# TensorE and ScalarE take ready products, and the first residual, ahead of the group norm's mean and variance

## What was changed

The order of instructions on TensorE and on ScalarE and the order of the PSUM tiles are changed. No instruction is added or taken away, and VectorE, GpSimd and the DMA queue keep their order.

```diff
--- before.py
+++ after.py
@@ -66,8 +66,8 @@
 def order_of_tiles():
 
     first = [("G", c) for c in range(4)]
-    light = [("N1", 0), ("N1", 1), ("M", 0), ("N1", 2), ("M", 1), ("N1", 3), ("M", 2), ("M", 3),
-             ("R", 0), ("R", 1), ("Y", 0), ("R", 2), ("Y", 1), ("R", 3), ("Y", 2), ("Y", 3)]
+    light = [("N1", 0), ("N1", 1), ("N1", 2), ("N1", 3), ("R", 0), ("M", 0), ("M", 1), ("R", 1), ("M", 2), ("M", 3),
+             ("Y", 0), ("R", 2), ("Y", 1), ("R", 3), ("Y", 2), ("Y", 3)]
     middle = [("N", 0), ("N", 1), ("D", 0), ("N", 2), ("D", 1), ("N", 3), ("D", 2), ("D", 3),
               ("H", 0), ("H", 1), ("H", 2), ("H", 3)]
     heavy = [("G", 0), ("G", 1), ("Z", 0), ("Z", 1), ("X", 0), ("Z", 2), ("X", 1), ("Z", 3), ("X", 2), ("G", 2),
@@ -687,21 +687,27 @@
                 gram(0, c)
             for t in range(EIGHTHS + 2):
                 f, g, h = t - 1, t - 2, t + 1
-                if h < EIGHTHS:
-                    mean(2 * h)
-                    variance(2 * h)
                 if 0 <= f < EIGHTHS:
                     times("N1", 2, f, 0)
                     times("N1", 2, f, 1)
+                if h < EIGHTHS:
+                    mean(2 * h)
+                if 0 <= f < EIGHTHS:
+                    times("N1", 2, f, 2)
+                    times("N1", 2, f, 3)
+                if g >= 0:
+                    residual(g, 0)
+                if h < EIGHTHS:
+                    variance(2 * h)
+                if 0 <= f < EIGHTHS:
                     gram2(f, 0)
-                    times("N1", 2, f, 2)
                     gram2(f, 1)
-                    times("N1", 2, f, 3)
+                if g >= 0:
+                    residual(g, 1)
+                if 0 <= f < EIGHTHS:
                     gram2(f, 2)
                     gram2(f, 3)
                 if g >= 0:
-                    residual(g, 0)
-                    residual(g, 1)
                     refined(g, 0)
                     column_sums("R", g, 0)
                     residual(g, 2)
@@ -714,14 +720,17 @@
                     column_sums("R", g, 3)
                     total("R", g)
 
-                if h < EIGHTHS:
-                    mean(2 * h + 1)
-                    variance(2 * h + 1)
                 if t < EIGHTHS:
                     times("N", 1, t, 0)
                     times("N", 1, t, 1)
+                if h < EIGHTHS:
+                    mean(2 * h + 1)
+                if t < EIGHTHS:
                     schur(t, 0)
                     times("N", 1, t, 2)
+                if h < EIGHTHS:
+                    variance(2 * h + 1)
+                if t < EIGHTHS:
                     schur(t, 1)
                     times("N", 1, t, 3)
                     schur(t, 2)
@@ -952,32 +961,37 @@
                 gram(0, c)
             for t in range(EIGHTHS + 2):
                 f, g, h = t - 1, t - 2, t + 1
+                if 0 <= f < EIGHTHS:
+                    for c in range(4):
+                        second_product(f, c)
                 if h < EIGHTHS:
                     deviation(2 * h)
+                if g >= 0:
+                    residual(g, 0)
                 if 0 <= f < EIGHTHS:
-                    second_product(f, 0)
-                    second_product(f, 1)
                     gram2(f, 0)
-                    second_product(f, 2)
                     gram2(f, 1)
-                    second_product(f, 3)
+                if g >= 0:
+                    residual(g, 1)
+                if 0 <= f < EIGHTHS:
                     gram2(f, 2)
                     gram2(f, 3)
                 if g >= 0:
-                    for c in range(4):
-                        residual(g, c)
+                    residual(g, 2)
+                    residual(g, 3)
                     keep_sums("R", g)
                 if t < EIGHTHS:
                     roots(1, t)
                     factor_rows(1, t)
 
-                if h < EIGHTHS:
-                    deviation(2 * h + 1)
                 if t < EIGHTHS:
                     first_product(t, 0)
                     first_product(t, 1)
                     schur(t, 0)
                     first_product(t, 2)
+                if h < EIGHTHS:
+                    deviation(2 * h + 1)
+                if t < EIGHTHS:
                     schur(t, 1)
                     first_product(t, 3)
                     schur(t, 2)
```

## The program it belongs to

```python
def _L0_conv_ref(W):
    W_eps = W + EPS * I
    alpha = 2.0 / (_fro(W_eps) + 1e-08)
    X = alpha * jnp.swapaxes(W_eps, -2, -1)
    for _ in range(NUM_ITERS):
        X = X @ (2.0 * I - W_eps @ X)
    residual = jnp.sqrt(jnp.sum((I - W_eps @ X) ** 2, axis=(-2, -1)))
    invalid = ~jnp.isfinite(X).all(axis=(-2, -1)) | ~jnp.isfinite(residual) | (residual > 1.0)
    X = jax.lax.cond(invalid.any(), lambda x: jnp.where(invalid[..., None, None], jnp.linalg.pinv(W_eps), x), lambda x: x, X)
    return X
...
x = x + _L0_conv_ref(_gn(x))
```

## The kernel as it stood

| | before |
|---|---|
| median of 3 runs, us | 2679.61 (2677.4 to 2686.99) |
| the profiled execution, us | 2681.2 |
| its span, us | 2679.5 |
| granted TensorE clock | 0.774 |
| busy VectorE (DVE), us | 1835.4 (68%) |
| busy TensorE (PE), us | 1615.1 (60%) |
| busy GpSimd (POOL), us | 871.3 (33%) |
| busy ScalarE (ACT), us | 403.1 (15%) |

### Its profile

How to read it: one execution, slowest core, us unless ns; L and a number is a source line. 1 busy time by engine, 2 the same in 40 slices (tenths; PEclk the granted TensorE clock), 3 DMA queues, 4 the chain that set the end, 5 groups by cost and what they waited for, 6 DMA issues and landing times.

```text
span 2679.5 us, 114895 instructions
## 1 busy us (share of the span) xinstructions
PE 1615.1 (60%) x52114; PEld 1464.9 (55%) x52114; DVE 1835.4 (68%) x4225; ACT 403.1 (15%) x569; POOL 871.3 (33%) x1580
## 2 busy tenths in 40 slices
PE   2074374485557457555745855646063699868992
PEld 2064364475446346554734755545053698758982
DVE  2867977687787868778786877881714766666663
ACT  0021121112112211311221131221030000000000
POOL 0423554444444444444444444451510000000000
PEclk9587686778778767877777787777585799978996
DMA  4212212313241231314123121301211000000000
GB/s 117 58 35 81 49 36 65 62 40 65 56 75 35 66 60 42 67 50 81 36 65 62 39 51 29 57 3 27 40 22 34 0 0 0 0 6 0 0 0 4
DMA packets 280126, 108.41 MB, mean 40 GB/s; under 512 B 275584, under 2 KB 275584, under 8 KB 275584
## 3 DMA queue, kind: packets, MB, share of 16 engines
q1 hardware_dynamic: 279680, 101.62, 18.0%
HBM read 67.76 MB, written 33.82 MB: 38 GB/s over the span
## 4 chain that ended last, share of the span: by engine, by line
PE 49%; DVE 25%; issue 16%; POOL 6%; ACT 2%; DMA 1%; SPq 1%; DVEq 0%; POOLq 0%; ACTq 0%
PE pair L550 28%; PE pair L776 12%; DVE hold L1151 4%; DVE tt L1149 4%; POOL ll L490 2%; POOL tp L488 2%; DVE dn L1145 2%; PE pair L783 2%; PE pair L784 2%; PE pair L602 2%; DVE stats L1071 1%; DVE hold L1132 1%; PE sums L665 1%; DVE rec L1143 1%; DVE tt L1176 1%
## 5 line engine op out<-in xcount | busy, mean ns | idle before, releaser
L488 POOL TENSOR_TENSOR tp<-dn,ll 128x31 f32<-128x31 f32 (+15 forms) x744 | 363.2, 488 | 830.9 <-DVE dn L1145 803.0
L490 POOL TENSOR_TENSOR ll<-ll,tp 128x31 f32<-128x31 f32 (+15 forms) x744 | 400.4, 538 | 58.3
L1151 DVE TENSOR_TENSOR hold<-hold,tt 128x961 f32<-128x961 f32 (+30 forms) x744 | 384.1, 516 | 25.7
L1149 DVE TENSOR_TENSOR tt<-hold,dn 128x961 f32<-128x961 f32 (+30 forms) x744 | 378.2, 508 | 25.6
L550 PE MATMUL pair<-vv,factor_t 32*32 32x96 f32 (+1 forms) x4096 | 154.1, 312 | 127.7 <-DVE factor_t L1174 95.4
L550 PE MATMUL pair<-vv,gg 32*32 32x64 f32 x8192 | 172.0, 249 | 67.6 <-issue 67.4
L550 PE MATMUL pair<-rows 32*32 32x64 f32 x8192 | 156.9, 239 | 89.8 <-issue 78.4
L550 PEld LDWEIGHTS pair<-vv,factor_t 32*32 32x32 f32 x4096 | 137.4, 146 | 133.7 <-DVE factor_t L1174 95.8
L550 PEld LDWEIGHTS pair<-vv,gg 32*32 32x32 f32 x8192 | 157.2, 128 | 96.9 <-issue 96.9
L550 PE MATMUL pair<-vv 32*32 32x64 f32 (+1 forms) x8192 | 170.6, 234 | 54.3 <-issue 46.3
L550 PEld LDWEIGHTS pair<-rows 32*32 32x32 f32 x8192 | 145.4, 122 | 98.4 <-issue 86.7
(11 more groups left out here) (191 smaller groups left out, 2559.5 us busy)
## 6 DMA issues: line engine op xcount, KB each, us to landing
rows<-normed SPq DMA_DIRECT2D x256, 128.0 KB, 3.3
gx<-x_dram SPq DMA_DIRECT2D x16, 1024.0 KB, 5.2
normed<-gx SPq DMA_DIRECT2D x16, 1024.0 KB, 4.5
xq<-x_dram SPq DMA_DIRECT2D x128, 128.0 KB, 3.7
out_dram<-xq SPq DMA_DIRECT2D x128, 128.0 KB, 3.0
corner<-normed SPq DMA_DIRECT2D x24, 16.0 KB, 1.9
xg<-x_dram SPq DMA_DIRECT2D x16, 16.0 KB, 1.9
out_dram<-answer SPq DMA_DIRECT2D x16, 16.0 KB, 1.7
```

The source lines that it names most:

```text
L488: link(nc.gpsimd.tensor_tensor(area, dn[:, k, k + 1:H].unsqueeze(2).broadcast_to([P, n, m]), ll[:, k, 0:m].unsqueeze(1).broadcast_to([P, n ...
L490: link(nc.gpsimd.tensor_tensor(ll[:, k + 1:H, 0:m], ll[:, k + 1:H, 0:m], area, ALU.subtract))
L1149: link(nc.vector.tensor_tensor(area, row.unsqueeze(2).broadcast_to([P, n, n]), down.unsqueeze(1).broadcast_to([P, n, n]), ALU.mult))
L1151: link(nc.vector.tensor_tensor(rest, rest, area, ALU.subtract))
```

## Measured

The edit saved 4.5% of the run time.

The changed kernel took 2564.28 us as the median of four runs, one of them disturbed (its clock was 0.24, at 6,123 us) and left out of the ratio; the other three took 2560.83 to 2566.62 us. The kernel before took 2678.51 us. The ratio is 0.9551, 95% interval 0.9528 to 0.9575: 4.5% faster.

What follows compares the result with a forecast made beforehand. VectorE's three factorisations were taken to pace the loop over eighths, up to about 2,025 us. The terms 2680 - 90 - 40 + 20 gave 2570 us, or 2550 if the first slot's wait went wholly; 2555 us was taken, range 2500 to 2625.

Steps and rivals of the forecast that it cites:

- The wait for the mean: TensorE, in front of the mean: 263.4 us in 16 pairs of matmuls, 16.5 us each, with products ready behind it.
- VectorE's waits for the residuals: First slot: 113.8 us over 24 waits should mostly go; 15 us for six eighths, 90 us, was counted.
- the last residual: First slot: residual 3 may still be about 4 us late after the change.
- the products and residuals 0 and 1 together: First slot: with second products and residuals 0 and 1 done ahead, VectorE's 113.8 us of waits should mostly go.
- VectorE's waiting for ScalarE's root: Second slot: the lead lets ScalarE reach the root sooner; 40 us of 55.0 us in 7 waits counted as won.
- the 96.6 us of waiting for `xh`: VectorE's 96.6 us for xh follow the third factor's own products and stay.
- The 20 us: Variance behind four products and a residual: normalisation may stall 1 to 2 us, sixteen times, about 20 us.
- the way in which the change might have lost: Late mean and variance cost VectorE 10 us in each of 16 normalisations, 160 us, about 2710 us; chance of slower 0.06.
- 15 us lower: First slot: its wait may go wholly, giving 2550 us in place of 2570 us; 2555 us was taken.

## Looking back

### Why the prediction was right, and which of its steps missed

**The cause.** TensorE's matmuls run in the order in which the kernel has them. Before, products and residuals stood behind the group norm's mean, which TensorE waited for during 263.4 us, and behind its variance, another 84.5 us. After, these waits are 28.5 and 17.1 us, TensorE's results come sooner, and VectorE, which paces the loop, waits about 118 us less: for TensorE itself, and for ScalarE, which reads what TensorE makes. The kernel took 0.9551 (0.9528 to 0.9575) of the time before, with the same work and nearly the same clock (0.774 and 0.777). The forecast of 2555 us with 2500 to 2625 us held the measured 2564.28 us. The Trainium skill, "TensorE: Matmul & The Clock Gate", section "Step-by-step: what each phase is for", says that "The MATMULs themselves stay in program order". The trace agrees. Before, the first product started within 0.1 us of the last of the variance's matmuls (917.37 + 0.59 us, then 917.89 us), although its factor was ready at 904.86 us (VectorE, then TensorE):

```profile
903.61 1.25 DVE L1174 STREAM_TRANSPOSE factor_t<-ll 128x1024 f32<-128x1024 f32 x1
```

```profile
917.89 5.35 PE L550 MATMUL pair<-vv,factor_t 32*32 32x96 f32 x128
```

**The wait for the mean: less of it could be won than the forecast said.** It spoke of 16.5 us in each pair of matmuls "with products ready behind it". In the step shown the mean came at 909.34 us after 14.54 us of waiting, and the factor was ready at 904.86, so the products were ready for the last 4.5 us of that wait, and for the 7.45 us in front of the variance. In total 181 us of the 302 us that left the mean and the variance came back as waiting for the factor (101.6 to 282.3 us), and 27.5 us as waiting for VectorE's transposes (25.4 to 52.9 us).

**First slot: right mechanism, too large by about 27 us.** The forecast was that VectorE's waits for the residuals, 113.8 us, give back 90 us. With the first slot alone changed the kernel took 0.9759 of the time, 65 us less. In the whole change that wait line fell from 113.8 to 51.3 us, by 62.5 us. The term that was mis-sized is the last residual, put at 4 us late in a step. VectorE takes each eighth of the maps in four chunks, and can refill `gg` for a chunk once its residual is done. Over the six steps its waits in front of the first three chunks fell from 74.1 to 6.1 us, but in front of the fourth chunk they rose from 39.7 to 45.2 us, which is 7.5 us in a step. The profile names a DMA of rows for 37.5 us of it, in five waits, and that DMA stands in the queue behind a store and another load. But with the load issued ahead of both, the line waited 43.9 us for TensorE and the ratio was 0.9552, so the residual was hardly any earlier than the rows.

**First slot: both halves of the reordering are needed.** The forecast took the products and residuals 0 and 1 together, and that is what the runs bear out. With the products alone ahead of mean and variance the kernel took 0.9949 (0.9932 to 0.9966): the lead went into 104.3 us of waiting for VectorE's transposes, 25.4 us before, and the residuals behind them started 1.7 us sooner in one step. With the residuals alone moved between the Gram products it took 0.9928 (0.9911 to 0.9944): TensorE, still late from the mean (257.5 us of waiting), made VectorE wait 41.0 us for the Gram products. Together they are worth 2.4%, twice the sum of the two. Between the Gram products TensorE has time for a residual only if its lead lets them start on time, and the lead is kept only if a residual fills their waits.

**Second slot: the size was too small, and one step was wrong.** In the second slot of a step mean and variance went behind ready products too. Of the 55.0 us of VectorE's waiting for ScalarE's root, 40 us were forecast to go, and 41.8 us went. But 13.7 us came back on the same line: the root now comes before GpSimd's triangle, and VectorE waits for the triangle 21 times, 37.8 us, in place of 15 times, 24.1 us. With the second slot alone changed it was 38.3 us, and with the first alone 23.9. And the forecast said that the 96.6 us of waiting for `xh` "follow the third factor's own products and stay". They fell to 70.6 us, and with the second slot alone changed to 70.9 us; that kernel took 0.9768 (0.975 to 0.9787), 62 us less. What the step overlooked is that Gram products of the next eighth stand on TensorE between the third factor and its products. In the kernel before, VectorE had the factor at 1070.43 us (1069.18 + 1.25) and TensorE began its products 11.5 us later:

```profile
1069.18 1.25 DVE L1174 STREAM_TRANSPOSE factor_t<-ll 128x1024 f32<-128x1024 f32 x1
```

```profile
1068.34 7.41 PE L550 MATMUL pair<-rows 32*32 32x64 f32 x336
...
1081.89 2.42 PE L550 MATMUL pair<-vv,factor_t 32*32 32x128 f32 x79
```

In the changed kernel (VectorE, then TensorE) it is 6.5 us, from 998.75 (997.50 + 1.25) to 1005.20 us, since TensorE began the Gram products 6.9 us ahead of the factor's being ready and not 2.1 us:

```profile
997.50 1.25 DVE L1188 STREAM_TRANSPOSE factor_t<-ll 128x1024 f32<-128x1024 f32 x1
```

```profile
991.82 6.78 PE L550 MATMUL pair<-rows 32*32 32x64 f32 x336
...
1005.20 5.37 PE L550 MATMUL pair<-vv,factor_t 32*32 32x128 f32 x128
```

Over the six steps in which these Gram products stand there, the delay from the factor to its products was 10.4 to 12.1 us before, 5.6 to 9.7 us in the changed kernel, 5.3 to 8.1 us with the second slot alone changed and 11.0 to 12.4 us with the first alone. So the second slot is what shortened it.

**New waits: put at 20 us, 7.1 us where they were looked for.** The 20 us were for the variance behind four products and a residual. VectorE's waits for mean and deviation rose by 7.1 us (from 4.3 + 2.3 to 10.7 + 3.0), so the way in which the change might have lost, 10 us in each of 16 normalisations, did not come about. Two new waits came where none was looked for: the 13.7 us for the triangle, and 15.6 us in two waits for Gram products in front of VectorE's transposes, which are there with the first slot alone changed too (15.9 us).

**The sum.** The terms were -90 - 40 + 20, which is -110 us, and the forecast was taken 15 us lower, as the wait in the first slot might go wholly. It did not: 51.3 us of it stayed. The profiled span fell by 119.3 us. VectorE's waits changed by -62.5 (residuals and rows), -41.8 (root), -26.0 (`xh`), +7.1 (mean and deviation), +13.7 (triangle), +15.6 (Gram products), and -24.6 in the rest, where the forecast had no term (-10.1 for `sq_in` and -9.6 for `vv` are the largest), which is -118.5 us. That the time came out so near is in part luck: the residuals gave 27 us less than forecast and the triangle and the Gram products took 29 us, while the normalisation took 13 us less than forecast, and `xh` and the smaller waits gave 51 us that were not counted.

### What to carry to other kernels

On an engine that works in order, look at what stands right behind each long wait. If it was ready, its place is ahead, and the worth of moving it is the wait that ends on its result, not the waiting that goes away in front: 302 us less in front of mean and variance gave 119 us, as 181 us came back in front of the factor. Before counting a wait as won, look when the inputs of what stands behind it come. Look one step further too, for whether the lead survives the next wait of the same engine; here most of it did only once a residual filled that gap. When a DMA is named as what ended a wait, ask how long before it the next candidate came, as taking the DMA away is worth no more than that.

### What the runs showed of the hardware

TensorE's granted clock was low right behind a wait, and the change did not cure that. In the kernel with the products alone ahead, a group of 128 records took 5.35 us right behind 9.87 us of waiting, and the next group of the same form 2.87 us, with only the mean's two matmuls between them; the granted clock of the two stretches was 0.50 (1.2 GHz) and 0.98 (nearly 2.4 GHz):

```profile
904.79:910.14 5.35, 5.35 (x129) 5.07 (x129) 5.32 (x7) 2.69 (x2) 1.11 (x2) 0.50 0.01 3
910.58:913.45 2.87, 2.87 (x129) 2.67 (x128) 2.73 (x5) 1.24 (x2) 0.51 (x2) 0.98 0.00 0
```

The columns are the stretch, its length, busy time of PE, PEld, DVE, ACT and POOL, the granted clock, the DMA share and GB/s. In the changed kernel the first product group still took 5.31 us, behind 10.08 us of waiting for the factor, and the mean clock is 0.777 against 0.774. The Trainium skill, "Perfetto Trace Analysis", section "Matmul Optimizations", says that the matmul engine scales power with utilization, so that matmuls should be run back to back in batches; these rows agree. Here the idle stretch is the wait for the factor, which this reordering left in place.
